# Expert 0's weight scales by way of TensorE, its splits beside the last output, and the last batch's norm inside the first expert tile

### Which function is being tuned?

```python
def reference(x, wqkv, wo, Wg, Wu, Wd, c, wmod):        # x (8, 512, 256) f32
    mod = (silu(c) @ wmod).reshape(8, 6, 1, 256)
    sa, ca, ga, sb, cb, gb = (mod[:, i] for i in range(6))
    ga, gb = (sign(g) * maximum(abs(g), 0.25) for g in (ga, gb))
    h = layernorm(x) * (1 + ca) + sa
    x = x + ga * attention(h)
    h = layernorm(x) * (1 + cb) + sb
    return x + gb * ffn(h)

def attention(h):                                        # 16 heads of 64
    q, k, v = split(h @ wqkv);  q, k = rope(q) / 8, rope(k)
    return softmax(causal(q @ k.T)) @ v, joined, @ wo

def ffn(h):                                              # 8 experts, 256 -> 1024 -> 256, all summed
    return sum((silu(h @ Wg[e]) * (h @ Wu[e])) @ Wd[e] for e in range(8))
```

### What does the change do?

Expert 0's three column maxima are now taken in heads 13 and 14 in one reduction each, into `w_top`. TensorE transposes them to three rows, VectorE reduces those to three values, takes their exponents and puts them on a diagonal; a matmul with a matrix of ones gives them back to every partition. The weight splits are issued between the parts of the last output, which now writes into the banks 6 and 7 (`pair`) and goes by `c` first, then `tt`. The gate product, residual, norm, transposes and modulation of batch 7 leave the attention block: they run in the expert block, around and within tile 0 of expert 0, with the transposes after chunk 5 of that tile (into banks of the second accumulator) and the low part in tile 1. Experts 0 and 1 come out of the loops over experts. Some small tensors move to the outer scope, and the memsets at the start of the expert block get smaller.

```diff
+                            if last and h == H - 1:
+                                pe.wait_ge(amax_done, 3)
+                                pe.wait_ge(pair_free, turn(B, 0))
+                                nc.tensor.transpose(bank[6][0:3, 0:P], w_top[:], ident32[:]).then_inc(top_full, 1)
                             if not first or h >= 1:
                                 context(*earlier(b, h, 1))
+                            if last and h == H - 1:
+                                pe.wait_ge(top_done, 1)
+                                nc.tensor.matmul(bank[7][:, 0:3], top_one[0:3, :].to_broadcast([3, P]), top_diag[:],
+                                                 start=True, stop=True).then_inc(amax_reduced, 3)
...
                     def last_output(half, chunks):
-                        for tt in (2 * half, 2 * half + 1):
-                            for c in chunks:
+                        for c in chunks:
+                            for tt in (2 * half, 2 * half + 1):
                                 rows = slice(tt * P, (tt + 1) * P)
                                 c_part = (ctx_hi[:, (B - 1) % 2, c, rows], ctx_lo[:, (B - 1) % 2, c, rows])
-                                last = three_passes(nc, last_banks[tt][:, 0:C], c_part,
-                                                    (wo_hi[:, c, :], wo_lo[:, c, :]), c == 0, c == CC - 1)
-                        return last
-
-                    pe.wait_ge(pair_free, turn(B, 0))
+                                three_passes(nc, pair[half][:, (tt % 2) * C:(tt % 2 + 1) * C], c_part,
+                                             (wo_hi[:, c, :], wo_lo[:, c, :]), c == 0 and tt % 2 == 0, c == CC - 1 and tt % 2 == 1)
+
                     context_columns(B - 1, H - 3, TT * H * B)
                     context(B - 1, H - 1)
                     pe.wait_ge(ctx_split, CC * B - 1)
+                    pe.wait_ge(pow_done, 3)
                     last_output(0, range(CC - 1))
                     context_columns(B - 1, H - 1, TT * H * B)
                     last_output(1, range(CC - 1))
                     pe.wait_ge(ctx_split, CC * B)
                     for half in range(2):
-                        last_output(half, (CC - 1,)).then_inc(pair_full, 1)
-                    transposes(B - 1, turn(B, 2))
...
-                    def scale_expert(i):
-
-                        if i:
-                            dve.wait_ge(amax_reduced, i)
-                        for piece in range(4):
-                            amax_piece(i, piece)
-                        find_bound(dve, i)
-                        guard_bound(dve, i)
-                        find_pow2(dve, 0, i, i)
-                        invert_pow2(dve, 0, i, i)
-                        find_alpha(dve, 0, i, i)
+                    def expert_tops(which):
+
+                        for i in which:
+                            last = nc.vector.tensor_reduce(w_top[:, i:i + 1], w_f[:, i, :], AX.X, ALU.max, apply_absolute_value=True)
+                        return last
+
+                    def expert_bounds():
+
+                        dve.wait_ge(top_full, 1)
+                        nc.vector.tensor_reduce(top[:], bank[6][0:3, 0:P], AX.X, ALU.max).then_inc(bound_done, 2)
+                        dve.wait_ge(bound_done, 2)
+                        nc.vector.tensor_scalar(top[:], top[:], TINY, None, ALU.max).then_inc(bound_done, 2)
+                        dve.wait_ge(bound_done, 4)
+                        nc.vector.tensor_scalar(top[:].bitcast(I32), top[:].bitcast(I32), EXPONENT, None, ALU.bitwise_and).then_inc(bound_done, 2)
+                        dve.wait_ge(bound_done, 6)
+                        nc.vector.tensor_scalar(top_diag[:], ident32[0:3, 0:3], top[:], None, ALU.mult).then_inc(top_done, 1)
+
+                    def expert_scales():
+
+                        dve.wait_ge(amax_reduced, 3)
+                        nc.vector.tensor_copy(w_pow2[:, 0, :], bank[7][:, 0:3]).then_inc(pow_done, 3)
+                        dve.wait_ge(pow_done, 3)
+                        nc.vector.reciprocal(w_ipow2[:, 0, :], w_pow2[:, 0, :]).then_inc(ipow_done, 3)
+                        dve.wait_ge(ipow_done, 3)
+                        nc.vector.tensor_tensor(w_alpha[:], w_ipow2[:, 0, :], w_step[:], ALU.mult).then_inc(alpha_done, 3)
...
+                            if last and h == H - 3:
                                 dve.wait_ge(w_in, 48)
-                            if last and h >= H - 3:
-                                scale_expert(h - (H - 3))
+                                expert_tops((0, 1))
+                            if last and h == H - 2:
+                                expert_tops((2,)).then_inc(amax_done, 3)
                             if last and h == H - 1:
-                                derive_first(dve, 0, 3)
-                                derive_second(dve, 0, 0)
...
+                    finish_context(B - 1, H - 2)
+                    expert_scales()
                     context_lo(B - 1, H - 3)
-                    finish_context(B - 1, H - 2)
                     finish_context(B - 1, H - 1)
+                    derive_first(dve, 0, 3)
+                    derive_second(dve, 0, 0)
+                    weights_lo(0)
                     context_lo(B - 1, H - 1)
-
-                    for half in range(2):
-                        gated(B - 1, half, turn(B, half), [z[:, 0:C] for z in last_banks[2 * half:2 * half + 2]])
-                        residual(B - 1, half, turn(B, half))
-                    statistics(B - 1)
-                    weights_lo(0)
                     weights_lo(1)
                     weights_lo(2)
-                    modulated_lo(B - 1)
...
+                    def weights_hi(i):
+                        act.wait_ge(alpha_done, i + 1)
+                        nc.scalar.activation(w_even[:, 0, i, :], w_f[:, i, :], ACT.Copy, scale=w_alpha[:, i:i + 1]).then_inc(w_hi_done, 1)
+
                     context_hi(B - 1, H - 3)
-                    context_hi(B - 1, H - 1)
-
                     act.wait_ge(st_full, 3 * H * B)
                     act.wait_ge(s_full, TT * H * B)
                     act.wait_ge(q_stacked, STACK * G * B)
                     act.wait_ge(k_stacked, STACK * G * B)
-                    for i in range(3):
-                        if i == 1:
-                            normalise(B - 1)
-                        act.wait_ge(alpha_done, i + 1)
-                        nc.scalar.activation(w_even[:, 0, i, :], w_f[:, i, :], ACT.Copy, scale=w_alpha[:, i:i + 1]).then_inc(w_hi_done, 1)
-                    modulated_hi(B - 1, turn(B, 2), rope_no(B - 1, G - 1, K) + 1)
-                    shifted_hi(B - 1, turn(B, 2))
+                    weights_hi(0)
+                    weights_hi(1)
+                    context_hi(B - 1, H - 1)
+                    weights_hi(2)
...
-                            if last and h >= H - 3:
-                                reduce_amax(pool, h - (H - 3), spare32[:])
...
-                    deviations(B - 1)
...
+                    sp.wait_ge(x1_done, 2)
+                    sp.dma_start(x1_v[:, LAST * TT:, :], x1_t[:]).then_inc(x1_stored, 16)
+                    sp.wait_ge(x1_stored, 16)
...
+                    def turn_last():
+
+                        pe.wait_ge(x1_xhat, 1)
+                        pe.wait_ge(x1_gated, 1)
+                        for k in range(KC):
+                            for tt in range(TT):
+                                last = nc.tensor.transpose(y_bank[1][k][:, tt * P:(tt + 1) * P], xhat[:, tt, k * P:(k + 1) * P], ident32[:])
+                        last.then_inc(x1_turned, 1)
+
+                    def expert(p, e, first=False):
+                        if first:
+                            for j in range(LAG, FC):
+                                up(0, 0, 0, j)
+                                down(0, 0, 0, 0, j - LAG)
+                                if j == 5:
+                                    turn_last()
+                            cross(0, 0, 0, 0, 0, 0, 1)
+                            pe.wait_ge(x1_read, 1)
+                            tile(0, 0, 1, 1)
+                            cross(0, 0, 1, 1, 0, 0, 2)
...
+                        if first:
+                            pe.wait_ge(x1_lo, 1)
                         cross(p, e, B - 2, 0, p, e, B - 1)
...
+                    def normalise_last():
+
+                        act.wait_ge(x1_shift, 1)
+                        for tt in range(TT):
+                            last = nc.scalar.activation(xhat[:, tt, :], x1_t[:, tt, :], ACT.Identity, scale=rstd[:, tt:tt + 1],
+                                                        bias=shift[:, tt:tt + 1])
+                        last.then_inc(x1_xhat, 1)
+
+                    def modulate_last():
+
+                        act.wait_ge(x1_turned, 1)
+                        for k in range(KC):
```

(165 more changed lines are left out.)

8 lines of the change are left out of this document (2 added, 6 removed).

### What did one profiled run look like?

One profiled execution on the slowest core, in us unless ns is written; L12 is line 12 of the kernel. 1 busy time (PEld: TensorE's weight loads), 2 busy tenths in 40 slices (PEclk: granted clock), 3 DMA queues, 4 the chain that ended last, 5 costly groups with the idle time before them and its releaser, 6 DMA issues.

```text
span 3069.8 us, 50674 instructions
## 1 busy us (share of the span) xinstructions
PE 2888.3 (94%) x20112; PEld 1593.7 (52%) x20112; DVE 1874.0 (61%) x3396; ACT 955.3 (31%) x1455; POOL 947.2 (31%) x708
## 2 busy tenths in 40 slices
PE   3799999999997499999999999999999999999999
PEld 2467777767766344444444444444444444444444
DVE  7666666666665366556556656556655655665655
ACT  2465566566565211111111111111111111111112
POOL 3377677767775211111102201101111110210120
PEclk8899999999999699999999999999999999999999
DMA  3333343234333110100100100010010010010002
GB/s 137 101 111 92 98 118 110 84 111 118 98 103 113 68 36 0 42 1 0 42 1 0 41 1 0 0 43 1 0 41 1 0 42 1 0 41 1 0 0 96
DMA packets 93183, 145.12 MB, mean 47 GB/s; under 512 B 6352, under 2 KB 54480, under 8 KB 92880
## 3 DMA queue, kind: packets, MB, share of 16 engines
q1 hardware_dynamic: 93008, 142.64, 15.1%
HBM read 100.67 MB, written 41.94 MB: 46 GB/s over the span
## 4 chain that ended last, share of the span: by engine, by line
PE 65%; issue 0%; DVE 0%; DVEq 0%; ACT 0%; ACTq 0%
PE bank L80 22%; PE bank L82 22%; PE bank L81 22%; DVE x_all L1412 0%; PE bank L1288 0%; DVEq L1195 0%; ACT yT L1315 0%; DVE acc L1338 0%; DVEq L1407 0%; DVEq L1412 0%; ACT silu_t L1300 0%; ACTq L1305 0%; DVEq L1409 0%; ACT L1298 0%; ACTq L1315 0%
## 5 line engine op out<-in xcount | busy, mean ns | idle before, releaser
L1296 ACT ACTIVATE silu_t<-bank,g_unscale 128x512 f32<-128x512 f32 x512 | 352.1, 688 | 1635.3 <-PE bank L82 1635.3
L1325 DVE SCALAR_TENSOR_TENSOR mid<-bank,mid_scale,silu_t 128x512 f32<-128x512 f32 x512 | 384.3, 751 | 772.1 <-PE bank L82 772.1
L1113 POOL TENSOR_TENSOR p_lo<-p,p_hi 128x1280 f16<-128x1280 f32 x128 | 340.7, 2661 | 204.7 <-ACT p_hi L1014 189.8
L80 PE MATMUL bank<-hT_hi,w_even 128*128 (+1 forms) x1024 | 388.9, 380 | 7.8 <-ACT silu_t L1300 7.6
L1330 DVE TENSOR_TENSOR mid_lo<-mid,mid_hi 128x512 f16<-128x512 f32 x512 | 384.0, 750 | 17.6
L81 PE MATMUL bank<-hT_lo,w_even 128*128 (+1 forms) x1024 | 388.9, 380 | 0.0
L82 PE MATMUL bank<-hT_hi,w_even 128*128 (+1 forms) x1024 | 388.9, 380 | 0.0
L80 PE MATMUL bank<-hT_hi,w_odd 128*128 (+1 forms) x1024 | 388.1, 379 | 0.0
L81 PE MATMUL bank<-hT_lo,w_odd 128*128 (+1 forms) x1024 | 388.1, 379 | 0.0
L82 PE MATMUL bank<-hT_hi,w_odd 128*128 (+1 forms) x1024 | 388.1, 379 | 0.0
L1328 DVE CAST mid_hi<-mid 128x512 f16<-128x512 f32 x512 | 261.4, 511 | 17.6
(11 more groups left out here) (190 smaller groups left out, 5050.9 us busy)
## 6 DMA issues: line engine op xcount, KB each, us to landing
rows<-qk_split SPq DMA_DIRECT2D x64, 512.0 KB, 3.4
w_even<-rows SPq DMA_DIRECT2D x128, 256.0 KB, 4.3
w_even<-rows SPq DMA_DIRECT2D x128, 128.0 KB, 2.6
w_f<-wg SPq DMA_DIRECT2D x10, 1024.0 KB, 5.0
w_f<-wu SPq DMA_DIRECT2D x10, 1024.0 KB, 7.2
w_f<-wd SPq DMA_DIRECT2D x10, 1024.0 KB, 9.6
x_all<-x SPq DMA_DIRECT2D x8, 512.0 KB, 9.0
x_t<-x SPq DMA_DIRECT2D x8, 512.0 KB, 5.9
```

The source lines that it names most:

```text
L80: nc.tensor.matmul(out, s[0], m[0], start=first, stop=False)
L1113: nc.gpsimd.tensor_tensor(p_lo[:, h % 2, :], p32[:, h % 2, :], p_hi[:, h % 2, :], ALU.subtract).then_inc(p_lo_done, 1)
L1296: nc.scalar.activation(silu_t[:, j % RING], g_bank[j % 2][:], ACT.Silu, scale=g_unscale[:, p:p + 1]).then_inc(silu_done, 1)
L1325: nc.vector.scalar_tensor_tensor(mid32[:, j % 2], u_bank[j % 2][:], mid_scale[:, p:p + 1], silu_t[:, j % RING], ALU.mult, ALU.mult).then_i ...
```

### How fast was the old version?

| | |
|---|---|
| time, median of 3 runs | 3072.36 us (3071.56 to 3072.47) |
| the profiled execution: its time, its span | 3071.63 us, 3069.8 us |
| PE, PEld busy | 2888.3 us (94%), 1593.7 us (52%) |
| DVE, ACT, POOL busy | 1874.0, 955.3, 947.2 us |
| the chain that ended last | PE 65% of the span, all in the experts' matmuls |

### Faster or slower?

The edit saved 1.6% of the run time.

| | before | after |
|---|---|---|
| time, median | 3072.06 us (3071.56 to 3072.47, 4 runs) | 3023.24 us (3022.2 to 3024.24, 4 runs) |
| span of the profiled execution | 3069.8 us | 3020.5 us |
| VectorE's low part of batch 6 (head 13, ahead of the changed stretch) | 983.83 us | 980.96 us |
| first matmul of expert 0 | 1062.49 us | 1013.62 us |

The ratio of the times is 0.9841 (0.9824 to 0.9858): 48.8 us, 1.6%, are saved. By the two traces 49.3 us of span come in three parts. 2.9 us lie ahead of the changed stretch. The changed stretch, from the low part of batch 6 to the first matmul of expert 0, went from 78.66 to 32.66 us: 46.0 us. The rest, behind that matmul, went from 2007.3 to 2006.9 us.

What follows compares the result with a forecast made beforehand. Between attention's last head and expert 0, TensorE follows VectorE, which waits three times for GpSimd's reductions. 28.4 + 17.5 - 1.5 = 44.4 us off 3072.36 gives 3028 us, 8 times in 10 between 3021 and 3036.

Steps and rivals of the forecast that it cites:

- a sooner start of expert 0 would be won in full: From expert 0 on, the chain that ended last is TensorE's, so an earlier start there shortens the time in full.
- 28.4 us for the three waits of VectorE: Last heads of attention: VectorE's waits for GpSimd's reductions over the partitions, 6.51, 9.86 and 12.07 us, are removed, 28.4 us together.
- 16.5 to 18.5 us from the tail: First gate product to expert 0, 20.5 us: moving splits and norm wins all but the change of block, 17.5 us in the sum.
- the change of block: Between attention and expert 0: 2 to 4 us of the 20.5 us were to remain.
- The transposes paid again, 1 to 2 us: TensorE pays the norm's eight transposes again, 1 to 2 us, counted as a loss of 1.5 us in the sum.
- 2 us of clock as a mere chance left out of the sum: Expert 0 starting without the long idle time before it may win some 2 us of clock; not in the sum.
- The other side, 3079 us: Norm's chain holds TensorE 20.5 us in tile 0 and a lower clock adds 31 us: 3079 us; slower by over 0.2%: 0.02.

### Why was the prediction right, and which terms were off?

The main cause of the gain is that three reductions over the partitions left GpSimd, in the last three heads: with the scales taken by way of TensorE and the tail left as it was the kernel took 3046.27 us, 26.0 us less than before, and with the three reductions put back into the changed kernel it took 3049.41 us, 26.2 us more. So their price is about the same with either tail (norm and splits in their old or new places). The second cause is the last batch's norm: with it put back behind the last output, together with the old start of the expert block, the kernel took 3042.66 us, 19.4 us more than with all three parts. The weight splits beside the last output are the third. Added to the scales with the norm left where it was they gave 3.6 us (3046.27 less 3042.66); taken out of the changed kernel they cost 6.4 us (3029.68 us).

The stretch from VectorE's low part of batch 6, in head 13, to the first matmul of expert 0 shows the same in the traces: 78.66 us before, 51.21 us with the scales by way of TensorE alone, 48.03 us with the splits moved too, 32.66 us after the change. These steps are firmer than those of the times, for between builds up to 4.5 us of difference lie ahead of the stretch, in operations that are the same. The forecast was 44.4 us of gain in three terms; the spans of the traces differ by 49.3 us: 27.4 us for the reductions (28.4 forecast), 18.6 us for the tail (17.5 forecast), 0.4 us won behind the first matmul of expert 0 (1.5 us lost, forecast), and 2.9 us ahead of head 13 (nothing forecast). That a sooner start of expert 0 would be won in full held: its first matmul came 48.9 us sooner.

- **28.4 us for the three waits of VectorE.** The forecast took off the whole idle time of VectorE before GpSimd's three answers. Measured: 26.0 us of time, and 27.4 us of the stretch. The size was right, and so was the path: before the change TensorE's products in these heads were released by VectorE's rows behind the answers, the last of them after 14.49 us:

```profile
1029.25 0.38 PE L717 MATMUL bank<-v_hi,p_hi 128*128 128x65 f16 x4 [14.49 <-DVE ctx_rows L852]
```

  What the forecast gave no reason for is the growth of the waits from 6.51 to 12.07 us. The second and the third are what is left of GpSimd's round when VectorE has done its own work in it, and that round is slow: before each reduction the profile shows some 6 us of idle time, and behind it some 7 us before the next elementwise operation. GpSimd before the change:

```profile
1001.21 2.60 POOL L1113 TENSOR_TENSOR p_lo<-p,p_hi 128x1280 f16<-128x1280 f32 x1 [7.32 <-issue]
1003.78 0.18 POOL L193 TENSOR_TENSOR spare<-neg_half 128x2 f32<-128x2 f32 x1
1009.97 0.39 POOL L194 PARTITION_ALL_REDUCE w_amax_all<-w_amax  x1 [6.01 <-issue]
```

  7.32 us idle, 2.60 us of low part (of the softmax's probabilities), 0.18 us, 6.01 us idle and 0.39 us of reduction are 16.5 us, and VectorE's answers came 16.5 us apart (993.92 and 1010.39 us). Ahead of the reductions the low parts had begun 4.8 to 6.4 us apart. A run with one single reduction ahead of the last low part had its scales as early as the change (999.50 against 999.68 us) and still lost 9.8 us, for there the low part held TensorE for 10.88 us; with the same reduction behind that low part, and the scales 7.9 us later, 6.4 us were lost. So asking GpSimd once saves most of the price; a rest stays, whether the answer comes early and work waits behind it, or late with none behind it.

- **16.5 to 18.5 us from the tail, less 1.5 us for the transposes.** The forecast let 2 to 4 us of the 20.5 us between the first gate product of batch 7 and expert 0 stand for the change of block. Measured: 18.6 us of the stretch (51.21 less 32.66 us): 3.2 us with the splits, 15.4 us with the norm. The splits and the last output ended together, as forecast (1011.69 and 1011.70 us), and 1.92 us of idle time were left before the first matmul. So the lower end was the right one, and the trace of before had it: there 1.93 us pass from the end of VectorE's last row of the norm (1059.34 plus 1.22 us) to that matmul. In time the norm and the splits gave 23.0 us (3046.27 less 3023.24), but 4.1 us of that lie ahead of the stretch in the two profiled executions.

- **The transposes paid again, 1 to 2 us, and 2 us of clock as a mere chance left out of the sum.** The forecast charged TensorE 1.5 us for the norm's transposes in the first expert tile, tile 0. Both came: 1.04 us of transposes and 0.63 us of a wait in tile 0 on one side, and on the other a first gate product 2.79 us after the first matmul in place of 4.68 us (1067.17 less 1062.49 us), 1.9 us. Taken together the span behind the first matmul is 0.4 us shorter, where the sum had it 1.5 us longer. This term was mis-sized by 2 us: the clock should have been in the sum, since before the change the granted clock was 0.50 from 1050 to 1060 us, ahead of expert 0, and its first matmul took 0.59 us, and after it the clock was 1.00 from 1000 us on and that matmul took 0.38 us. The run with the splits put behind the last context columns shows the same from the other side: 5.55 us of idle time, a first matmul of 0.58 us, and the first gate product 5.32 us after it.

- **2.9 us ahead of the stretch, not in the sum.** The windows there show the clock: before, it was 0.98 in five windows of about a batch each, after in three, whose operations the change leaves as they were. The window from 317 to 430 us, before and then after (start and end, length, busy us and instructions of PE, PEld, DVE, ACT, POOL, granted clock, DMA share, GB/s):

```profile
317.00:430.00 113.00, 107.32 (x1354) 82.53 (x1351) 74.36 (x160) 69.13 (x111) 81.22 (x45) 0.98 0.36 104
```

```profile
317.00:430.00 113.00, 109.33 (x1397) 84.56 (x1396) 75.37 (x164) 70.28 (x114) 84.07 (x45) 1.00 0.39 109
```

  What lowers it in some batches and not in others stays open. The loss comes in steps: between VectorE's low parts of two batches, up to batch 5, lie 112.2 to 112.4 us or some 110.6 us, and between those of batches 0 and 1 also 108.6 us. All five builds with the norm in the expert block took 108.6 us there, the three with it in the attention block 110.7 to 112.3 us. The same build can differ by such a step too: the changed kernel took 3022.2, 3022.3, 3024.2 and 3024.2 us, and the profiled execution is one of the lower two. So the 2.9 us may come with the norm's move or with chance; no run tells them apart.

- **The other side, 3079 us,** needed the norm's chain over four engines to hold TensorE in tile 0. It did not: VectorE had the norm's statistics at 1020.15 us, GpSimd and ScalarE were through with their parts at 1024.14 us, and the transposes began at 1035.14 us, with no wait.

### What carries over to other kernels?

When an engine waits for another's answer, follow what the other one does before and behind it: here the pace was set by GpSimd's whole round of 16.5 us, and neither the reduction's 0.39 us nor the wait that VectorE showed gave it. A reduction of a few columns over the partitions can go by a transpose, a row reduction and a matmul with ones: here it cost TensorE 0.27 and 0.35 us and a wait of 0.40 us. A chain over four engines at a border of two stages can be worth moving whole into the next stage's first tile, if the engine that sets the pace there asks for it late enough: here 11 us passed between the norm's end and the transposes. Count the clock of the matmuls behind a gap into the gap's price.

### What did the runs show of the hardware that was not expected?

- In the last heads GpSimd's reduction over the partitions took 0.38 to 0.39 us by the profile, whose spans on GpSimd are rough, with 5.70 to 6.01 us idle ahead of it behind an elementwise operation, and 6.77 to 7.63 us idle behind it before the next one, whose input was long there. The Trainium skill, GPSIMD Engine Reference, section When to use GPSIMD, says that GpSimd is the only option for a reduction across partitions; the change's trace shows another, with 5.6 us from the last column maximum (991.72 us) to the powers on all partitions (997.35 us), 3.2 us of it before TensorE came to the transpose. Here the measurement decides.

- VectorE's cast to f16 took 6.50 us in place of 0.43 us. VectorE and GpSimd at that time:

```profile
1022.67 6.50 DVE L1412 CAST mid_hi<-mid 128x512 f16<-128x512 f32 x1
1029.20 0.69 DVE L1414 TENSOR_TENSOR mid_lo<-mid,mid_hi 128x512 f16<-128x512 f32 x1
...
1031.18 0.43 DVE L1412 CAST mid_hi<-mid 128x512 f16<-128x512 f32 x1
```

```profile
1021.97 6.92 POOL L1574 MEMSET acc<- 128x8192 f32 x1
```

  The cast ended at 1029.17 us, GpSimd's memset of the accumulator at 1028.89 us. The Trainium skill, SBUF — State Buffer, section Who interferes with whom, says that VectorE in a two-port mode, which a cast can enter, and GpSimd take a shared pair of ports as a whole, so that the second one waits for the first to end; the trace agrees. TensorE, two chunks ahead, lost only the 0.63 us named above. A product of 128x3 elements with both inputs in SBUF (`w_alpha`) took 1.95 us beside GpSimd's low part in the change, ending 0.02 us after it (999.68 and 999.66 us), and 0.16 us in the run with one reduction, where no such operation ran beside it. It went the other way too: GpSimd's first row of the norm, 128x4 elements, took 2.21 us beside a weight split of VectorE before the change and in the run with the scales alone, and 0.20 us in the change and with the norm put back, where no split ran beside it.
